# Cross-attention and a routed feed-forward layer: the first expert table spread over two sequences' maxima, router logits behind the second layer's matmuls, outer weights ahead of the last table

**Trace summary.** The page is one execution under the profiler, slowest core; times in us unless marked ns, Lnnn a source line. Parts: engine busy times, 40 slices in busy tenths (PEclk is TensorE's granted clock), DMA queues, the critical chain, the costliest instruction groups (busy, mean ns, idle before and its releaser), DMA issues.

```text
span 326.9 us, 11086 instructions
## 1 busy us (share of the span) xinstructions
PE 309.2 (95%) x3611; PEld 262.1 (80%) x3611; DVE 202.1 (62%) x654; ACT 208.0 (64%) x597; POOL 212.7 (65%) x355
## 2 busy tenths in 40 slices
PE   8899999999999999999998899999999999999990
PEld 8666767777777777777776789889999999999980
DVE  2757678688887888887797655375435353434310
ACT  2357777867777776867757655555666656565640
POOL 6695767849789989899763578667353535353441
PEclk9999999999999999999999999999999999999996
DMA  7999920000001010000111311323212122121100
GB/s 219 313 399 405 336 40 2 2 3 3 18 18 35 19 34 19 34 19 34 34 67 51 101 40 58 105 77 95 68 49 72 49 67 64 56 70 48 53 12 0
DMA packets 19165, 26.07 MB, mean 80 GB/s; under 512 B 3206, under 2 KB 14343, under 8 KB 19121
## 3 DMA queue, kind: packets, MB, share of 16 engines
q1 hardware_dynamic: 15616, 18.56, 18.2%
q0 software_dynamic: 2784, 6.45, 5.6%
q10 hardware_dynamic: 720, 0.48, 0.6%
HBM read 17.85 MB, written 7.95 MB: 79 GB/s over the span
## 4 chain that ended last, share of the span: by engine, by line
PE 85%; DVE 5%; issue 2%; DMA 2%; ACT 2%; POOL 1%; POOLq 1%; DVEq 0%; SPq 0%; ACTq 0%
PE bank L562 18%; PE bank L308 10%; PE bank L385 10%; PE bank L546 10%; PE bank L368 6%; PE bank L573 5%; PE bank L315 4%; PE bank L331 3%; PE bank L477 3%; PE bank L431 3%; PE bank L462 2%; PE bank L346 2%; PE bank L441 2%; PE bank L435 2%; DVE NM L767 2%
## 5 line engine op out<-in xcount | busy, mean ns | idle before, releaser
L767 DVE TENSOR_REDUCE NM<-bank 128x4 f32<-128x512 f32 x128 | 84.5, 675 | 20.5 <-PE bank L368 20.4
L619 ACT ACTIVATE Ex<-bank 128x512 f32<-128x512 f32 x128 | 70.5, 612 | 32.2 <-PE bank L315 32.2
L562 PE MATMUL bank<-H,W2s 128*128 128x128 f32 x624 | 76.5, 276 | 0.0
L1193 POOL DMA_INDIRECT out<-OUT,G x39 | 39.1, 1004 | 56.3 <-DVE OUT L1006 53.9
L562 PEld LDWEIGHTS bank<-H,W2s 128*128 128x128 f32 x624 | 72.7, 192 | 0.1
L990 DVE COPY Ws<-WAll 128x774 f32 x39 | 22.6, 579 | 63.8 <-PE bank L573 59.4
L725 ACT ACTIVATE H<-bank,Ws 128x128 f32<-128x128 f32 x78 | 28.7, 368 | 47.5 <-PE bank L562 47.5
L716 ACT ACTIVATE H<-bank,Ws 128x128 f32<-128x128 f32 x156 | 44.6, 369 | 5.3 <-PE bank L546 2.9
L546 PE MATMUL bank<-GT,Ws 128*128 128x128 f32 x312 | 41.7, 277 | 1.8 <-ACT GT L707 1.0
L1139 POOL DMA_INDIRECT scratch<-Rows,pos x32 | 33.8, 1055 | 12.2 <-DVE pos L851 6.7
L546 PEld LDWEIGHTS bank<-GT,Ws 128*128 128x128 f32 x312 | 37.9, 192 | 2.8 <-ACT GT L707 1.4
(11 more groups left out here) (119 smaller groups left out, 499.5 us busy)
## 6 DMA issues: line engine op xcount, KB each, us to landing
G<-scratch SPq DMA_DIRECT2D x39, 128.5 KB, 2.1
W2All<-in_w SPq DMA_DIRECT2D x8, 512.0 KB, 11.0
WAll<-in_wa SPq DMA_DIRECT2D x8, 387.0 KB, 10.4
Rows<-in_x SPq DMA_DIRECT2D x7, 256.0 KB, 5.8
ctxs<-in_ctxT SPq DMA_DIRECT2D x7, 256.0 KB, 6.0
scratch<-PadTile SPq DMA_DIRECT2D x9, 128.5 KB, 11.6
out<-OUT,G POOLq DMA_INDIRECT x39, 2.4
B<-in_b SPq DMA_DIRECT2D x1, 512.0 KB, 16.0
```

Source lines behind the costliest of these rows:

```text
L562: ins = mm(ps2[h][:, 0:P], W2s[:, u, f * D2 + h * P:f * D2 + (h + 1) * P], H1[:, u, f, :], start=(f == 0), stop=(f == 3))
L619: A(Ex[:, n % 2, t * 512:(t + 1) * 512], psT[t][:, :], ACT.Exp, scale=SCALE).then_inc(S["exp_done"], 1)
L767: V.tensor_reduce(NM[:, n % 2, 32 * t:32 * t + NJ], (psT[0], psT[1], psS[0], psS[1])[t][:, :].rearrange("p (a b) -> p a b", b=P), axis=AX. ...
L1193: G_.indirect_dma_start(out=out, out_offset=bass.IndirectOffsetOnAxis(ap=G[:, c % NG6, 2 * D:ROW].bitcast(I32), axis=0), in_=OUT[:, c % NU ...
```

**Timings so far.**

- median of 3 runs: 329.31 us (328.39 to 330.18)
- the profiled execution: time, span: 328.65 us, 326.9 us
- TensorE matmul (PE) busy: 309.2 us, 95% of the span
- VectorE (DVE) / ScalarE (ACT) / GpSimd (POOL) busy: 202.1 / 208.0 / 212.7 us
- chain that ended last: PE 85%, DVE 5%, issue 2%, DMA 2%, ACT 2%
- mean granted clock of TensorE, share of full: 0.991

**Task.**

```python
def block(x, ctx):
    q = heads(layernorm(x) @ Wq.T + bq)      # 16 heads of 8
    k, v = heads(ctx @ Wk.T + bk), heads(ctx @ Wv.T + bv)
    a = softmax(q @ k.T * 8 ** -0.5) @ v
    x = x + merge(a) @ Wo.T + bo
    n = layernorm(x)
    e = argmax(n @ Wr + br)                  # one of 8 experts per token
    h = gelu(n @ W1[e] + b1[e])              # 128 -> 512
    h = gelu(h @ W2[e] + b2[e])              # 512 -> 256
    return x + h @ W3[e] + b3[e]             # 256 -> 128
```

**Patch.** Three parts change, and no result does.

1. The first table was made by VectorE in two blocks, each operation waiting for the one before it: counts behind the slot of sequence NB-4, rows behind the next. It becomes eight steps, one behind each of the four maxima of sequences NB-2 and NB-1, and each step waits for the one before it at its own start.
2. In TensorE's turns the second layer of tile c-1 is issued ahead of the router's small matmuls (logits and ranks), no longer behind them.
3. In turn TAIL, VectorE copies the outer weights (copy_outer) ahead of last_counts, no longer behind it.

```diff
--- before.py
+++ after.py
@@ -593,10 +593,10 @@
                     load(m, c + 1)
                 if i is not None and pair_if(i, 7) is not None:
                     normed2_t(pair_if(i, 7), i)
+                if c >= 1:
+                    layer2(m, c - 1)
                 if i is not None and i % 2:
                     small(i)
-                if c >= 1:
-                    layer2(m, c - 1)
             late_heads_t(NB - 3, 0)
             load(0, 0)
             all_tiles(pe, turn, TAIL, NG6)
@@ -884,12 +884,16 @@
                     residual(i - 4)
                 if seq(i + 2):
                     maxima(i + 2, 0)
+                if seq(i + 2) and i + 2 >= NB - 2:
+                    first_table(4 * (i + 4 - NB) + 0)
                 if rp is not None:
                     places(rp, 1)
                 if rc is not None:
                     choice(rc, 1)
                 if seq(i + 2):
                     maxima(i + 2, 1)
+                if seq(i + 2) and i + 2 >= NB - 2:
+                    first_table(4 * (i + 4 - NB) + 1)
                 if rp is not None:
                     places(rp, 2)
                 if rc is not None:
@@ -899,6 +903,8 @@
                 norm_sums(i)
                 if seq(i + 2):
                     maxima(i + 2, 2)
+                if seq(i + 2) and i + 2 >= NB - 2:
+                    first_table(4 * (i + 4 - NB) + 2)
                 if rp is not None:
                     places(rp, 3)
                 if rc is not None:
@@ -908,6 +914,8 @@
                 norm_means(i)
                 if seq(i + 2):
                     maxima(i + 2, 3)
+                if seq(i + 2) and i + 2 >= NB - 2:
+                    first_table(4 * (i + 4 - NB) + 3)
                 if rc is not None:
                     choice(rc, 4)
                 if pair_if(i, 5) is not None:
@@ -923,6 +931,39 @@
                 tabs[0] += 1
                 ins.then_inc(S["c_tab"], 1)
                 dve.wait_ge(S["c_tab"], tabs[0])
+
+            def first_table(step):
+
+                again = lambda: dve.wait_ge(S["c_tab"], tabs[0])
+                def next_one(ins):
+                    tabs[0] += 1
+                    ins.then_inc(S["c_tab"], 1)
+                if step == 0:
+                    dve.wait_ge(S["rk_in"], QA)
+                    next_one(V.tensor_tensor(cnti[:], base[:, QA % 2, :], C[:, C_REGION:C_REGION + NE], op=ALU.subtract))
+                    return
+                again()
+                if step == 1:
+                    next_one(V.tensor_scalar(cnti[:], cnti[:], 7, None, op0=ALU.arith_shift_right))
+                elif step == 2:
+                    next_one(V.tensor_copy(ntile[:], cnti[:]))
+                elif step == 3:
+                    next_one(V.tensor_tensor(cumw[:], C[:, C_TRI:C_TRI + 64].rearrange("p (a b) -> p a b", b=NE),
+                                             ntile[:].unsqueeze(1).to_broadcast([P, NE, NE]), op=ALU.mult))
+                    next_one(V.tensor_scalar(skip[:], ntile[:], -float(P), float(REGION), op0=ALU.mult, op1=ALU.add))
+                elif step == 4:
+                    next_one(V.tensor_reduce(cum[:], cumw[:], axis=AX.X, op=ALU.add))
+                elif step == 5:
+                    next_one(V.tensor_tensor(past[:, 0:NA], C[:, C_JT:C_JT + NA].unsqueeze(2).to_broadcast([P, NA, NE]),
+                                             cum[:].unsqueeze(1).to_broadcast([P, NA, NE]), op=ALU.is_ge))
+                elif step == 6:
+                    next_one(V.tensor_tensor(pastn[:, 0:NA], past[:, 0:NA],
+                                             skip[:].unsqueeze(1).to_broadcast([P, NA, NE]), op=ALU.mult))
+                else:
+                    next_one(V.tensor_reduce(tdone[:, 0:NA], pastn[:, 0:NA], axis=AX.X, op=ALU.add))
+                    again()
+                    V.tensor_tensor(trow_i[:, 0:NA], tdone[:, 0:NA], C[:, C_ROWA:C_ROWA + NA], op=ALU.add
+                                    ).then_inc(S["tables"], 1)
 
             def tiles_before():
 
@@ -945,17 +986,6 @@
                                 ).then_inc(S["tables"], 1)
 
 
-
-            def first_counts():
-                dve.wait_ge(S["rk_in"], QA)
-                link(V.tensor_tensor(cnti[:], base[:, QA % 2, :], C[:, C_REGION:C_REGION + NE], op=ALU.subtract))
-                tiles_before()
-
-            def first_rows():
-                link(V.tensor_scalar(skip[:], ntile[:], -float(P), float(REGION), op0=ALU.mult, op1=ALU.add))
-                experts_past(NA)
-                V.tensor_tensor(trow_i[:, 0:NA], tdone[:, 0:NA], C[:, C_ROWA:C_ROWA + NA], op=ALU.add
-                                ).then_inc(S["tables"], 1)
 
             def first_taken():
 
@@ -1008,6 +1038,8 @@
             def turn(m, c):
                 e = dve.value_load(column(wexp_i, m, c), min_val=0, max_val=NE - 1)
                 copy_outer(m, c, e)
+                if isinstance(m, int) and c == TAIL:
+                    last_counts()
                 if c >= NU:
                     result(m, c - NU)
                 copy_inner(m, c, e)
@@ -1024,10 +1056,6 @@
                         ins = V.tensor_scalar(Km[:, 0, j, :].bitcast(F32R), Kf[:, 0, :],
                                               C[:, C_MASK + j:C_MASK + j + 1], 0.0, op0=ALU.mult, op1=ALU.add)
                     ins.then_inc(S["km_first"], 1)
-                if i == NB - 4:
-                    first_counts()
-                if i == NB - 3:
-                    first_rows()
             experts_of(0, NA)
             first_taken()
             dve.wait_ge(S["tables"], 2)
@@ -1044,8 +1072,6 @@
                     slot(NB + 1)
                 if NU <= c <= TAIL:
                     slot(NB + c - 1)
-                if c == TAIL:
-                    last_counts()
                 turn(m, c)
                 if c == TAIL:
                     last_rows()
```

**Effect.** Slower: a run takes 0.77% more time than it did.

| | before | after |
|---|---|---|
| median of 22 runs each | 328.80 us | 331.41 us |
| profiled execution: time, span | 328.65 us, 326.9 us | 330.73 us, 328.9 us |
| mean granted clock of TensorE in it | 0.991 | 0.988 |

The changed kernel is slower: ratio 1.0077, interval 1.0062 to 1.0093. All ratios and intervals, and the table by clock behind the experiments, leave out executions that took over 1.5% more than the fastest of their kernel, so the ratios are not the quotients of the medians. Its 22 executions part by their mean granted clock: the five at 0.991 or 0.992 took 329.56 to 330.32 us, the seventeen at 0.977 to 0.988 took 330.66 to 333.21 us.

The account below looks back on a forecast made before the run. TensorE was taken to set the time, through its waits ahead of tile 10's first layer (220.6 us). The terms -0.35 - 0.7 + 0.1 + 0.5 - 0.1 make -0.55 us: 328.7 us, range 327.3 to 329.7.

Parts of the forecast that it names:

- the gain of 0.35 us for the first table: TensorE's 0.4 us wait for On: spreading the first table frees On, maxima cost a little, counted as -0.35 us.
- the three waits for x2T: TensorE's waits for the x2T copy, 1.6 us: the second layer covers all; the first, 0.7 us, counts in full.
- Two of them, 0.9 us: The x2T waits behind the residual at 193.75 us: 0.9 us saved becomes a longer wait for tile 7's gather.
- with 0.1 us more: At the gather of tile 7: the later ranks may add 0.1 us to the wait.
- the path from the residual to tile 7: From 193.75 us through GpSimd's scatters and the store at 200.84 us to tile 7's gather: claimed not to shorten.
- The ranks of turn 7 come later on VectorE: Turn 7: rank matmuls behind the second layer start VectorE's ranks some 0.5 us later, VectorE full until tile 10's weights.
- From tile 10 on there are only matmuls: From tile 10's first layer (220.6 us) the waits chain holds only matmuls nearly to the end; only moving that moment counts.
- the forecast's terms for the other two parts: Ahead of tile 10: -0.7 us for x2T, 0.1 and 0.5 us back for ranks, -0.1 us for the outer weights.
- The outer weights ahead of the last table give 0.1 us: VectorE's copy of the outer weights: the third part only reorders work ahead of it, counted as 0.1 us back.
- The way to the other side, 330.5 us: Delayed ranks and steps between the maxima each cost about 1 us more than counted: 330.5 us; chance of slower 0.08.

**Why the prediction was wrong.**

The forecast was 328.7 us, a gain of 0.55 us on the 329.31 us of the first three executions (which makes 328.76 us). Over 22 executions each, the kernel before took 328.80 us and the changed one 331.41 us: it became 0.77% slower (0.62 to 0.93%). The step that failed is the gain of 0.35 us for the first table: in its place the table added about 1.7 us (0.52%) to the other two parts.

**The main cause** is the first table in single steps, by way of TensorE's clock. With that part alone the median was 332.89 us against 328.40 us (ratio 1.0103, 1.0054 to 1.0151); with the other two parts alone it was 329.07 us (ratio 1.0025, 1.0010 to 1.0040), and the table on top of these took the ratio to 1.0077 (1.0062 to 1.0093). The table's last step stands ahead of the second norm's factors on VectorE; GpSimd's scatter of sequence 19 waits for those, and the gather of tile 0 for the scatter.

TensorE then waited 0.70 us for tile 0 in the changed kernel's profile (1.83 us with the table alone), and its granted clock from 181 to 185 us was 0.58, where it had been 1.00. The lower level of 1.2 GHz cost 1.59 us on the first layer of tile 0 and the work behind it. Over all executions, the 17 of the changed kernel with a mean clock of 0.988 or less had a median of 331.77 us and the 5 that kept 0.991 or more 329.71 us: the fall, with the waits that go with it, makes about 2.1 us. With matmuls of zeros in the idle time all seven executions kept the clock and took 329.63 us, like those five; the ratio to the kernel before fell only from 1.0077 to 1.0055 (1.0036 to 1.0075), and these intervals overlap.

The Trainium skill, page "TensorE: Matmul & The Clock Gate", section "HAM oscillation — how this bites in real kernels", tells of waits for DMA between groups of matmuls after which the next group starts at half the clock. The trace agrees in kind, with 0.58 granted behind the wait for a gather. Not every such wait did it: behind those of 1.06, 0.78 and 1.12 us for tiles 7, 8 and 11 the clock stayed at 1.00.

Step by step:

- *The steps of the table free On (the attention output that VectorE scales for TensorE) at little cost to the maxima, and give 0.35 us.* The size was fair: TensorE came 0.56 us earlier to the end of the attention part. The step that failed is that it was booked as a gain. The transpose of tile 0 follows, and its gather had come some 0.3 us ahead of it; the time saved turned into idle time, the late scatter made it longer, and the clock fell. The prediction priced what the steps do to TensorE and not what they push back on VectorE for GpSimd.
- *The second layer covers the three waits for x2T (the copy of the normalised rows for the router), 1.6 us.* Right: all three are gone.
- *Two of them, 0.9 us, come back at the gather of tile 7, with 0.1 us more.* Near in size: tiles 7 and 8 together wait 1.06 + 0.78 = 1.84 us, 1.08 us more than the 0.76 us before. The reason given, that the path from the residual to tile 7 does not shorten, held only roughly: it took 13.78 us before, 13.37 us with the order of the turns alone, and 12.64 us in the changed kernel.
- *The ranks of turn 7 come later on VectorE and cost 0.5 us at the weights of tile 10.* That wait grew from 0.67 to 1.00 us, but not by the ranks alone: with the ranks of turn 7 put back it was still 1.12 us, and 1.03 us with the idle time filled as well. The step also followed only VectorE. The same ranks give the places for GpSimd's scatters, and the store of tile 5 stands behind these. It came 1.46 us later, in a turn that itself ran 0.72 us late, and TensorE waited 1.12 us for tile 11 in that buffer. With the idle time filled, putting the ranks back ahead of the second layer removed this wait and took the median from 329.63 to 328.97 us, both with the clock kept, so this is the second cause, of about 0.7 us. Between the ratios, 1.0055 (1.0036 to 1.0075) and 0.9999 (0.9972 to 1.0025), the step is larger; but they come from two chips, and on the second one the kernel before had a mean clock of 0.988 or less in 6 executions, against 15 that kept 0.990 or more. The ranks are not the only way to that wait: with the table alone, and the ranks where they were, TensorE waited 1.11 us for tile 11.
- *From tile 10 on there are only matmuls, so that moment is the end.* This failed: with the table left in its blocks TensorE was 0.69 us ahead at the first layer of tile 10 (the forecast's terms for the other two parts make 0.20 us), and 0.44 us behind at that of tile 11.
- *The outer weights ahead of the last table give 0.1 us.* This was not tried alone. With the ranks of turn 7 early again VectorE idled 2.23 us at that copy for a third layer, with the table's counts queued behind it, and the wait for the weights of tile 10 stayed at 1.12 us. So the reorder can also cost.
- *The way to the other side, 330.5 us: the delayed ranks and the steps between the maxima cost more.* It named both parts that lost and came nearest, but not how: the last maxima started only 0.34 us later, and the rest went through GpSimd, the gathers and the clock.

What stays open is how the loss divides exactly between the two causes, since the wait for tile 0 and the clock behind it differ from one execution to the next, and why the clock fell in 17 executions and not in the other 5. By the ratios the table alone cost more (1.03%) than all three parts together (0.77%), but these intervals overlap.

**What to carry to other kernels.**

When operations are moved on one engine, list what each later operation on that engine releases elsewhere: a table step of two small operations ahead of two tiny factors held up a scatter, a gather and TensorE. A gather that causes no wait in the profile may have no slack at all, so before a saving ahead of it is booked, its landing time is to be compared with the moment that the engine would now arrive. And idle time on TensorE is to be priced with the clock behind it: 0.70 us of waiting, close behind others, was followed by 1.59 us lost to the lower clock. Before a ratio is read, the clock of both sides is to be looked at: here one edit seemed level with the kernel before in part because that kernel had lost its clock too.

**What the runs showed of the hardware.**

The clock fell without any single long idle time: in the changed kernel's profile the waits between 172 and 181 us were 0.51, 0.51, 0.70 and 0.66 us, and with the factors moved ahead the third was only 0.23 us and the clock still fell in that execution. The kernel before has the others of these waits and kept 1.00 in its profile. But it can lose it too: on one chip its mean clock was 0.988 or less in 1 execution and 0.990 or more in 22, on another in 6 and 15. Waits of 0.78 to 1.12 us between 207 and 225 us left the changed kernel's clock at 1.00.

An indirect scatter of 128 rows took 2.77 us from issue to landing in one execution and 3.85 us in another, behind the same GpSimd work. The Trainium skill, page "DMA: Bandwidth & Descriptors", section "Anatomy of one DMA — SWDGE (gpsimd) path", gives a fit of 2.0 us plus the bytes over 436 KB per us, which makes an estimate of 2.3 us for these 131,584 bytes; both measured values lie above it. They count from the start of GpSimd's instruction, which itself lasted 1.06 us.
